# Gate and up projections as exact integer levels, scaled at the eviction, with Silu on ScalarE

## The edit

All four k-tiles of gate and up go to TensorE as integer levels. Each k-tile's sum has a bank of its own, and the scale (one value for each partition) is applied when the bank is evicted: ScalarE writes three of the eight sums of a tile, VectorE multiplies and adds the other five, and GpSimd adds the two half sums of the gate, multiplies by the activation and takes the low half. The activation is ScalarE's Silu. From the third row tile on, both batches are one part of 1024 tokens, with pairs of banks. The levels of the next tile are copied by ScalarE; dequantising, rounding and the remainder of gate and up are gone. The scales of all tiles are loaded once.

```diff
+PARTS = [(0, (0,)), (1, (0,)), (0, (1,)), (1, (1,))] + [(i, tuple(range(NB))) for i in range(2, FT)]
+NP = len(PARTS)
+NGRP = 2 * KT
+ACT_EVICTS = [(0, 0), (0, 2), (1, 0)]
+DVE_EVICTS = [(0, 1), (0, 3), (1, 1), (1, 2), (1, 3)]
...
+        pair = [ctx.enter_context(nc.psum_tensor(f"pair{i}", [P, 2 * DM], F32)) for i in range(4)]
+        bank = [pair[i // 2][:, i % 2 * DM:(i % 2 + 1) * DM] for i in range(8)]
...
+        def group_bank(p, k):
+            if p < 2:
+                return bank[(0, 2, 3, 4)[k]]
+            if p < 4:
+                return bank[(1, 5, 6, 7)[k]]
+            return pair[k][:]
...
             # TensorE
+            def wait_bank(p, m, k):
+                if m == 1:
+                    wait_evicted(pe, p, 0, k)
+                elif p in (1, 3) or p > 4:
+                    wait_evicted(pe, p - 1, 1, k)
...
+            def hidden(p, m):
+                i, batches = PARTS[p]
+                for k in range(KT):
+                    w = slice(m * DM + k * P, m * DM + (k + 1) * P)
+                    wait_bank(p, m, k)
+                    for n, b in enumerate(batches):
+                        o, s = group_bank(p, k)[:, n * L:(n + 1) * L], slice(b * L, (b + 1) * L)
+                        nc.tensor.matmul(o, f_hi[:, i % 2, w], xT_hi[:, k, s], start=True, stop=False)
+                        last = nc.tensor.matmul(o, f_hi[:, i % 2, w], xT_lo[:, k, s], start=False, stop=True)
+                    last.then_inc(lv_mm, 1)
+
+            for p, (i, _) in enumerate(PARTS):
+                pe.wait_ge(f_levels, i + 1)
+                if p == 2:
+                    pe.wait_ge(xt_lo_done, 2 * NT)
+                hidden(p, 0)
+                if p < 2:
+                    transpose_x2(NC + 2 + p)
+                hidden(p, 1)
...
                     if i == 0 and t % 2 == 0:
+                        wait_evicted(pe, NP - 1, 1, t // 2)
...
             # ScalarE
+            def copy_levels(i):
+                act.wait_ge(s_fq, (i + 1) * 16)
+                if i > 1:
+                    act.wait_ge(lv_mm, part_done(i - 2) * NGRP)
+                nc.scalar.activation(f_hi[:, i % 2, :], f_q[:], ACT.Copy).then_inc(f_levels, 1)
...
+            def evict(p, m, k):
+                act.wait_ge(lv_mm, group(p, m, k))
+                if m == 1:
+                    wait(act, h_lo_done, p - 1)
+                    out_ = f_u[:, p % 2, 0:width(p)]
+                elif k == 0:
+                    wait(act, g_silu, p - 1)
+                    out_ = f_g[:, p % 2, 0:width(p)]
+                else:
+                    wait(act, g_sum, p)
+                    out_ = f_b[:, 0:width(p)]
+                nc.scalar.activation(out_, group_bank(p, k), ACT.Copy, scale=scale_of(p, m, k)).then_inc(act_evict, 1)
+
+            def silu(p):
+                act.wait_ge(g_sum, p + 1)
+                wait(act, h_done_ffn, p)
+                nc.scalar.activation(f_th[:, 0:width(p)], f_g[:, p % 2, 0:width(p)], ACT.Silu).then_inc(g_silu, 1)
+
+            def high_half(p):
+                act.wait_ge(h_done_ffn, p + 1)
+                nc.scalar.activation(h_hi[:, PARTS[p][0], tokens(p)], f_u[:, p % 2, 0:width(p)], ACT.Copy
+                                     ).then_inc(h_hi_done, 1)
+
+            for p in range(NP):
+                if p > 0:
+                    silu(p - 1)
+                evict(p, 0, 0)
+                if 2 < p < NP - 1:
+                    copy_levels(p - 1)
+                if p == NP - 1:
+                    split_down(0)
+                evict(p, 0, 2)
+                if p < 2:
+                    copy_x2(NC + 2 + p)
+                evict(p, 1, 0)
+                if p == NP - 1:
+                    split_down(1)
+                if p > 0:
+                    high_half(p - 1)
+            silu(NP - 1)
+            high_half(NP - 1)
...
             # GpSimd
+            def add_gate(p):
+                w = slice(0, width(p))
+                pool.wait_ge(act_evict, p * len(ACT_EVICTS) + 2)
+                pool.wait_ge(dve_evict, p * len(DVE_EVICTS) + 2)
+                nc.gpsimd.tensor_tensor(f_g[:, p % 2, w], f_g[:, p % 2, w], f_b[:, w], ALU.add).then_inc(g_sum, 1)
+
+            def product(p):
+                w = slice(0, width(p))
+                pool.wait_ge(g_silu, p + 1)
+                pool.wait_ge(dve_evict, (p + 1) * len(DVE_EVICTS))
+                nc.gpsimd.tensor_tensor(f_u[:, p % 2, w], f_u[:, p % 2, w], f_th[:, w], ALU.mult).then_inc(h_done_ffn, 1)
+
+            def low_half(p):
+                pool.wait_ge(h_hi_done, p + 1)
+                hs = h_hi[:, PARTS[p][0], tokens(p)].bitcast(F32)
+                nc.gpsimd.tensor_tensor(h_lo[:, PARTS[p][0], tokens(p)], f_u[:, p % 2, 0:width(p)], hs, ALU.subtract
+                                        ).then_inc(h_lo_done, 1)
+
+            for p in range(NP):
+                if p > 0:
+                    product(p - 1)
+                if p == NP - 1:
+                    split_down(0)
+                add_gate(p)
+                if p > 0:
+                    low_half(p - 1)
+            split_down(1)
+            product(NP - 1)
+            low_half(NP - 1)
...
             # VectorE (dequant, whole_sums, the pair loop and low_half are gone)
+            def evict(p, m, k):
+                dst = (f_u if m == 1 else f_g)[:, p % 2, 0:width(p)]
+                dve.wait_ge(lv_mm, group(p, m, k))
+                dve.wait_ge(act_evict, p * len(ACT_EVICTS) + (3 if m == 1 else 1))
+                n = p * len(DVE_EVICTS) + DVE_EVICTS.index((m, k))
+                if k > 1:
+                    dve.wait_ge(dve_evict, n)
+                nc.vector.scalar_tensor_tensor(out=dst, in0=group_bank(p, k), scalar=scale_of(p, m, k), in1=dst,
+                                               op0=ALU.mult, op1=ALU.add).then_inc(dve_evict, 1)
+
+            for p in range(NP):
+                if p == NP - 1:
+                    dequant_down(0)
+                evict(p, 0, 1)
+                if p == 0:
+                    x2_part(2, NT - 1)
+                evict(p, 0, 3)
+                if p < 2:
+                    x2_part(3, NC + 2 + p)
+                if p == NP - 1:
+                    dequant_down(1)
+                for k in range(1, KT):
+                    evict(p, 1, k)
```

More of the change, by code:

```diff
@@ L31 @@
 FT = FI // P
-KS = KT - 1
-SW = KS * P
 EPS = 1e-5
@@ L55, with part_done @@
 AFTER = 2 * NC - 1
+PARTS = [(0, (0,)), (1, (0,)), (0, (1,)), (1, (1,))] + [(i, tuple(range(NB))) for i in range(2, FT)]
[3 more added lines that the diff above has]
+DVE_EVICTS = [(0, 1), (0, 3), (1, 1), (1, 2), (1, 3)]
+def part_done(i):
+    return max(p for p, (f, _) in enumerate(PARTS) if f == i) + 1
 def tiles_in_part(p, rounds):
@@ L70, in last_user, with mixer_and_ffn @@
     return (back[-1], 0) if back else (max(m for m in range(NTILE) if same[m] == same[n]), 1)
-def mixer_and_ffn(nc, x, win, wdt, wo, parg, hpar, consts, gu_q, gu_s, gu_last, dn_q, dn_s, out):
+def mixer_and_ffn(nc, x, win, wdt, wo, parg, hpar, consts, gu_q, gu_s, dn_q, dn_s, out):
     cum_dram = nc.dram_tensor("cum_dram", [NB * NH, L], F32, kind="Internal").ap()
@@ L97, in mixer_and_ffn @@
         ident, tri, mask4, ones = (con[:, i, :] for i in range(4))
+        f_sc = sb("f_sc", [P, FT, 2, KT], F32)
+        sb("to_512_bytes", [P, 56], F32)
         mix = ExitStack()
@@ L134, in mixer_and_ffn @@
         f_s = sb("f_s", [P, 2 * DM], F32, ffn)
-        f_last = sb("f_last", [P, FT // 2, 4], F32, ffn)
-        f_pair = sb("f_pair", [P, 2, 2], F32, ffn)
         f_hi = sb("f_hi", [P, 2, 2 * DM], F32R, ffn)
         f_lo = sb("f_lo", [P, 2, 2 * DM], F32R, ffn)
-        f_g = sb("f_g", [P, 2, L], F32, ffn)
-        f_u = sb("f_u", [P, 2, L], F32, ffn)
-        f_th = sb("f_th", [P, L], F32, ffn)
+        f_g = sb("f_g", [P, 2, T], F32, ffn)
+        f_b = sb("f_b", [P, T], F32, ffn)
+        f_th = sb("f_th", [P, T], F32, ffn)
+        f_u = sb("f_u", [P, 2, T], F32, ffn)
         h_hi = sb("h_hi", [P, FT, T], F32R, ffn)
@@ L144, in mixer_and_ffn @@
         ffn.close()
-        bank = [ctx.enter_context(nc.psum_tensor(f"bank{i}", [P, DM], F32)) for i in range(8)]
+        pair = [ctx.enter_context(nc.psum_tensor(f"pair{i}", [P, 2 * DM], F32)) for i in range(4)]
+        bank = [pair[i // 2][:, i % 2 * DM:(i % 2 + 1) * DM] for i in range(8)]
         B_OP, B_XT, B_S, B_YD, B_YO = bank[3:8]
@@ L179, in mixer_and_ffn @@
         s_down = [sem(f"s_down{i}") for i in range(2)]
[L180 to L184, removed]
+        s_fsc, f_levels = sem("s_fsc"), sem("f_levels")
+        f_w, f_hi_done, f_lo_done = (sem(n) for n in ("f_w", "f_hi_done", "f_lo_done"))
+        lv_mm, act_evict, dve_evict = (sem(n) for n in ("lv_mm", "act_evict", "dve_evict"))
+        g_sum, g_silu, h_done_ffn, h_hi_done, h_lo_done, dn_mm, shift_done = (
+            sem(n) for n in ("g_sum", "g_silu", "h_done_ffn", "h_hi_done", "h_lo_done", "dn_mm", "shift_done"))
```

(153 more changed lines are left out.)

## What the kernel has to compute

```python
def dequant(q, s, g=128):                 # W[o, i] = q[o, i] * s[o, i // g], q int in [-8, 7]
    O, In = q.shape
    return (q.reshape(O, In // g, g).astype(s.dtype) * s[:, :, None]).reshape(O, In)

def ffn(x):                               # x [2, 512, 512], I = 1792
    Wg, Wu, Wd = dequant(gate_q, gate_s), dequant(up_q, up_s), dequant(down_q, down_s)
    gate_score = silu(einsum('bsh,ih->bsi', x, Wg))
    intermediate = gate_score * einsum('bsh,ih->bsi', x, Wu)
    return einsum('bsi,hi->bsh', intermediate, Wd)

x = x + layernorm(mixer(layernorm(x)))    # Mamba-2 mixer, 64 heads, 8 groups
x = x + layernorm(ffn(layernorm(x)))
```

## Baseline

| | before |
|---|---|
| median of 3 runs | 1130.36 us (1129.32 to 1131.23) |
| the profiled execution's own time | 1129.05 us |
| span of the profiled execution | 1127.3 us |
| TensorE busy over the span | 1088.1 us (97%) |
| VectorE, ScalarE, GpSimd busy over the span | 896.6, 650.4, 716.4 us |
| first hidden part starts on TensorE | 900.96 us |
| between 940 and 1060 us: TensorE busy in each 20 us | 20.00 us |
| between 960 and 980 us: VectorE, ScalarE, GpSimd busy | 16.51, 11.77, 3.69 us |

### One profiled run, no edit

One profiled execution on the slowest core, in us unless ns is written; L12 is line 12 of the kernel. 1 busy time (PEld: TensorE's weight loads), 2 busy tenths in 40 slices (PEclk: granted clock), 3 DMA queues, 4 the chain that ended last, 5 costly groups with the idle time before them and its releaser, 6 DMA issues.

```text
span 1127.3 us, 18300 instructions
## 1 busy us (share of the span) xinstructions
PE 1088.1 (97%) x5824; PEld 886.2 (79%) x5824; DVE 896.6 (80%) x1399; ACT 650.4 (58%) x1293; POOL 716.4 (64%) x646
## 2 busy tenths in 40 slices
PE   5889999999999999999999999999998799999996
PEld 4668888888888888888888888888886588888885
DVE  6888788888878787888788888879789888888514
ACT  3757566756667566657566756666545355565212
POOL 5277876878686777777786878686758911111323
PEclk9999999999999999999999999999999999999998
DMA  6232324433342423242323333332224212332422
GB/s 234 65 114 78 83 66 114 96 81 85 114 94 67 121 67 106 60 126 83 78 66 113 100 86 80 111 94 67 67 75 118 81 57 98 98 96 84 137 75 75
DMA packets 119752, 104.44 MB, mean 93 GB/s; under 512 B 5616, under 2 KB 99440, under 8 KB 118640
## 3 DMA queue, kind: packets, MB, share of 16 engines
q1 hardware_dynamic: 119664, 103.35, 32.8%
HBM read 100.70 MB, written 2.62 MB: 92 GB/s over the span
## 4 chain that ended last, share of the span: by engine, by line
PE 88%; POOL 5%; DVE 5%; issue 1%; ACT 1%; DMA 0%; SPq 0%; POOLq 0%; DVEq 0%; ACTq 0%
PE bank L410 23%; PE bank L412 23%; PE bank L411 23%; PE bank L526 5%; PE bank L534 4%; PE bank L543 4%; PE bank L510 2%; DVE acc L1056 1%; PE bank L609 1%; PE bank L608 1%; PE bank L506 1%; POOL ln_rs L881 1%; POOL ysq L955 1%; PE bank L481 1%; POOL zbuf L950 1%
## 5 line engine op out<-in xcount | busy, mean ns | idle before, releaser
L410 PE MATMUL bank<-xT_hi,w_hi 128*128 128x512 f32 x640 | 258.7, 404 | 1.8 <-DVE gate L1067 1.8
L412 PE MATMUL bank<-xT_hi,w_lo 128*128 128x512 f32 x640 | 253.9, 397 | 0.0
L411 PE MATMUL bank<-xT_lo,w_hi 128*128 128x512 f32 x640 | 253.2, 396 | 0.0
L1056 DVE SCALAR_TENSOR_TENSOR acc<-bank,par,acc 128x511 f32<-128x511 f32 (+2 forms) x288 | 214.8, 746 | 44.5 <-ACT acc L678 37.7
L711 ACT ACTIVATE cumb<-cumb,tab 128x128 f32<-128x128 f32 x512 | 156.0, 391 | 0.0
L950 POOL TENSOR_TENSOR zbuf<-ybuf,gate 128x512 f32<-128x512 f32 x64 | 87.9, 1373 | 95.3 <-DVE ybuf L1215 95.3
L412 PEld LDWEIGHTS bank<-xT_hi,w_lo 128*128 128x128 f32 x640 | 120.5, 188 | 28.9
L410 PEld LDWEIGHTS bank<-xT_hi,w_hi 128*128 128x128 f32 x640 | 120.4, 188 | 28.5 <-issue 2.7
L411 PEld LDWEIGHTS bank<-xT_lo,w_hi 128*128 128x128 f32 x640 | 120.9, 189 | 26.2
L964 POOL TENSOR_TENSOR z_lo<-zbuf,z_hi 128x512 fp32r<-128x512 f32 x64 | 86.7, 1355 | 66.5 <-ACT z_hi L787 66.5
L1077 DVE SCALAR_TENSOR_TENSOR xc<-th,acc 128x512 f32<-128x512 f32 x96 | 102.5, 1067 | 26.7 <-ACT th L689 15.8
(11 more groups left out here) (149 smaller groups left out, 2414.1 us busy)
## 6 DMA issues: line engine op xcount, KB each, us to landing
cumb<-cum_dram SPq DMA_DIRECT2D x64, 512.0 KB, 5.5
w_raw<-in_win SPq DMA_DIRECT2D x72, 256.0 KB, 3.0
ecum<-ecum_dram SPq DMA_DIRECT2D x96, 128.0 KB, 3.5
wo_raw<-in_wo SPq DMA_DIRECT2D x8, 1024.0 KB, 8.5
f_q<-in_gu_q SPq DMA_DIRECT2D x14, 512.0 KB, 3.5
f_s<-in_gu_s SPq DMA_DIRECT2D x14, 384.0 KB, 4.2
f_q<-in_dn_q SPq DMA_DIRECT2D x14, 256.0 KB, 2.6
f_s<-in_dn_s SPq DMA_DIRECT2D x14, 256.0 KB, 3.4
```

Of the source, the lines that this page charges most:

```text
L410: nc.tensor.matmul(o, l_hi, r_hi, start=first, stop=False)
L411: nc.tensor.matmul(o, l_hi, r_lo, start=False, stop=False)
L412: return nc.tensor.matmul(o, l_lo, r_hi, start=False, stop=final)
L1056: last = nc.vector.scalar_tensor_tensor(out=acc[:, k % 2, d:L], in0=bank[BANKS[n]][:, 0:L - d], scalar=par[:, u // NB, p0 + TAPS - 1 - d:p ...
```

## Timing with the edit

The kernel now needs 3.2% less time.

The kernel after takes 1094.11 us (median of 4 runs, 1093.35 to 1094.95) against 1129.84 us, a ratio of 0.9683 with a 95% interval of 0.9666 to 0.9700. That is 35.7 us less; 30 were forecast, and the time lies inside the range. The sum behind the forecast does not hold, though: the feed-forward stage gave 24 us, and the stretch ahead of it, which is the mixer, with the same instructions up to its last unit, gave 10.

| stage (us) | before | after | difference |
|---|---|---|---|
| start to the first hidden matmul | 900.7 | 890.8 | -10.0 |
| hidden parts | 141.0 | 113.6 | -27.4 |
| of these the four narrow parts of row tiles 0 and 1 | 21.1 (the same 4 parts) | 23.3 | +2.2 |
| of these row tiles 2 to 13 | 119.9 | 90.3 | -29.6 |
| down projection | 76.3 | 79.5 | +3.2 |

A forecast was written before the change was run, and what follows sets the result against it. GpSimd was to become the limit by a little: twelve wide tiles 91 us, four narrow parts 17, draining 2, so 110 instead of 141 us, about 31 less, with the rest unchanged: 1100 us, between 1092 and 1113.

The forecast's parts named there:

- its 31 us: Hidden part of the feed-forward stage: 110 instead of 141 us, about 31 us less.
- the range of 1092 to 1113: Whole kernel: 1092 us if TensorE alone sets the pace, 1113 us if GpSimd takes 2.9 us a pass.
- 168 products less at 0.227 us, 38 us of TensorE's work: Hidden parts: matmuls fall from 616 to 448, and 168 x 0.227 = 38 us of TensorE's work leave.
- The passes of the other engines from their rows: Wide hidden tiles, from profile rows: GpSimd 2.46 us a pass, VectorE 1.24 an eviction, ScalarE about 1.06 a pass.
- The forecast's way to a slower kernel: Hidden tiles: GpSimd beside busy VectorE needs 10.4 us a tile, kernel near 1135 us; chance of slower 0.04.
- GpSimd becomes the limit, 7.6 us a wide tile: Wide hidden tiles: GpSimd's three passes take some 7.6 us with hand-overs, against TensorE's 7.3; twelve tiles are 91 us.
- Four narrow parts in 17 us: Start of the hidden parts: four narrow parts, entangled with the end of the second normalisation, take some 17 us.
- Two us to drain ahead of the down projection: End of the hidden parts: draining the last evictions before the down projection takes 2 us.
- The mixer ahead stays: Mixer, ahead of the feed-forward stage: its time stays as before.

## Looking back

### Why the prediction held, and where its sum was wrong

The kernel went from 1129.8 to 1094.1 us by two causes, and each was measured by itself.

- **The levels, the evictions and Silu: 24.6 us.** With the change made but the mixer's weights put back to their old place in SBUF the kernel took 1104.7 us against 1129.3. As forecast, 168 of TensorE's 616 products of gate and up left, TensorE had set the pace there, and the other engines nearly kept up with the new one.
- **The place of the mixer's weights: about 10.6 us.** The kernel before, with 672 unused bytes ahead of the mixer's tiles, took 1118.4 us instead of 1129.3. The kernel after lost 10.6 us when only `w_hi` and `w_lo`, the weights of the input projection, were moved back by 352 bytes, and nothing (1092.7 us) when every tile of the kernel, the moving operand too, was moved by 352 bytes. Products of the input projection stand 233 to 235 ns apart at the old place and 227 at the new one. Where TensorE does not stop, a set of three takes 18 ns less on average (702 and 684), and there are 640 sets, from which about 11.5 us would follow, an estimate.

That the 35.7 us stand as near to the forecast's 30 as they do is partly luck: the second cause was not foreseen, and it more than made up for what the first fell short of its 31 us. With the first alone, at 1104.7 us, the time would still have been inside the range of 1092 to 1113.

The forecast's steps, one by one:

- *168 products less at 0.227 us, 38 us of TensorE's work.* Right: 448 are left, and the most common spacing in the hidden parts stayed at 227 ns.
- *The passes of the other engines from their rows.* Right: 2.42 us for GpSimd (2.46 forecast), 1.28 for VectorE (1.24), 1.05 to 1.12 for ScalarE (1.06). The forecast's way to a slower kernel was GpSimd beside a busy VectorE at 1.73 us for 512 columns, 3.46 for 1024. In the wide tiles it did not happen. VectorE's evictions there read a bank and one tile in SBUF; where VectorE dequantises the down weights from two tiles in SBUF, GpSimd's passes did get longer, 2.87 us for the last gate sum and 1.72 for 512 columns (instead of 1.29) at 1008.87 us. No run tests that as the reason.
- *GpSimd becomes the limit, 7.6 us a wide tile.* The number was right (7.55), the limit was not. When GpSimd's work was cut by 1.1 us a tile the period stayed at 7.55 us; when VectorE's last eviction of up was cut by 0.5 us it fell to 7.46. What set it was a ring of waits: TensorE's last gate sum and first sum of up (2.2 us), ScalarE's eviction of the latter (1.12 us), three evictions by VectorE that add the other sums of up to it one after the other (4.12 us), and then TensorE may write the last of these bank pairs with the next gate sum. The forecast added up each engine's work (VectorE 6.7 of 7.55 us) and never followed the waits once round. The 7.46 us are a second ring, not GpSimd's 7.26 us of work: GpSimd's gate sum (2.42 us), ScalarE's Silu and next gate eviction (1.06 and 1.10), VectorE's two gate evictions (2.70), then the next gate sum.
- *Four narrow parts in 17 us.* Mis-sized: 23.3. TensorE's own work there is 15.4 us (64 products and two sets of transposes). VectorE's first evictions queue behind the last moments and residuals of the second normalisation, and TensorE stops twice, for the normalised tokens and for an eviction of the gate:

```profile
894.62 0.66 PE L583 MATMUL pair<-con,xin 128*128 128x128 f32 x4 [1.78 <-DVE xin L1069]
...
897.84 0.50 PE L616 MATMUL pair<-xT_hi,f_hi 128*128 128x512 f32 x1 [2.10 <-DVE f_g L1336]
...
898.76 0.63 PE L617 MATMUL pair<-xT_lo,f_hi 128*128 128x512 f32 x1
899.18 0.63 PE L616 MATMUL pair<-xT_hi,f_hi 128*128 128x512 f32 x1
```

Behind these stops its granted clock falls: eight products from 898.76 to 901.74 us start 0.43 us apart, TensorE at its 1.2 GHz level, and between 900 and 905 us the clock was 0.81 on average. Before, the same four parts, of 22 products each, took 21.1 us, with no stop. The rows of after for this stretch, by window (us of the stretch, then busy time and count of TensorE, its weight loads, VectorE, ScalarE and GpSimd, the granted clock, the DMA share and GB/s):

```profile
890.00:900.00 10.00, 5.78 (x24) 4.14 (x25) 9.72 (x21) 4.36 (x6) 3.41 (x6) 0.92 0.01 2
900.00:905.00 5.00, 5.00 (x21) 4.04 (x20) 4.14 (x7) 3.62 (x6) 2.77 (x3) 0.81 0.00 0
905.00:914.00 9.00, 8.44 (x33) 5.60 (x33) 7.41 (x11) 7.11 (x12) 7.21 (x7) 1.00 0.07 12
```

- *Two us to drain ahead of the down projection.* The down projection took 3.2 us longer: TensorE stops ahead of the second and of the third row tile of down (0.8 and 2.1 us) for the remainder of the down weights, which GpSimd takes between its passes of the last hidden tile. In GpSimd's timeline of after, the remainder for the second ends at 1010.6 us, and that for the third starts at 1016.45, behind two passes of the last tile:

```profile
1008.87 1.72 POOL L999 TENSOR_TENSOR f_lo<-f_s,f_hi 128x512 fp32r<-128x512 f32 x1
1010.55 2.39 POOL L1024 TENSOR_TENSOR f_u<-f_u,f_th 128x1024 f32<-128x1024 f32 x1
1014.11 2.39 POOL L1030 TENSOR_TENSOR h_lo<-f_u,h_hi 128x1024 fp32r<-128x1024 f32 x1 [1.17 <-ACT h_hi L857]
1016.45 1.72 POOL L999 TENSOR_TENSOR f_lo<-f_s,f_hi 128x512 fp32r<-128x512 f32 x1
```

- *The mixer ahead stays.* This step failed outright. Two lines of the change, a table `f_sc` and an unused tile `to_512_bytes`, are allocated ahead of the mixer's tiles, and the forecast did not count them as a change to the mixer. The stage's 31 us were 24, the mixer's 0 were 10, and the two errors largely cancelled.

### What to carry to other kernels

An allocation that moves is a change to every stage whose tiles lie behind it: compare the starts of matmuls in stages that the diff does not touch, and try weights and moving operand at the same place within 512 bytes. When work moves from the engine that set the pace to others, add up each engine, but also follow the waits from engine to engine until they come back to the first. The longest round sets the period even where no engine is full, and behind it may stand another that is hardly shorter (here 7.55 and 7.46 us). And price the first and last tiles apart, because there the other engines' queues still hold, or already hold, work of the neighbouring stage.

### What the runs showed of the hardware

- The time of a matmul depended on where its weights lie in SBUF against its moving operand. With fp32r weights and 512 moving columns at a granted clock of 1.00, starts were 227 ns apart when both lay at the same place within 512 bytes (128 and 128, or 480 and 480), and 233 to 235 when the weights were off by 64 or by 352 bytes. The Trainium skill, "TensorE: Matmul & The Clock Gate", Part 2 ("What happens when you issue a matmul"), gives TensorE two independent read ports, one for the streamed operand and one for the weights. Read plainly, the place would then cost nothing; these runs measure 6 to 8 ns a product, and the measurement decides. That the reads of the two collide is the likeliest reading, but how they do is not shown. No run moved the moving operand without the tiles beside it, and offsets of 128 and 256 bytes were not tried.
- The spacing depends on what went before. In the kernel after, behind TensorE's small matmuls the products of the output projection needed ten gaps of 224 to 314 ns to come down to 227, and behind input products slowed by their place they needed five to eight.
- In the wide tiles VectorE's eviction that multiplies and adds took 0.75 us for 512 columns from PSUM and 1.28 for 1024, GpSimd's two-operand pass 1.30 and 2.42: on both, one wide pass was cheaper than two narrow ones, by 0.22 and 0.18 us.
